# A four-layer cross-attention kernel: the scores of its two key-masked layers on 64 rows a head, without padded queries

## The chip, the cores and the metric

One Trainium2 chip, eight cores. Each core runs the same program on its own rows: a batch of four sequences, two cores a sequence. There is no traffic between cores. The metric is the device time in microseconds of the slowest core. Engines: TensorE (PE, matmuls; PEld its weight loads), VectorE (DVE), ScalarE (ACT), GpSimd (POOL), and the DMA queues, most of them fed by SyncE (SP).

## The reference

Four layers in a chain, then the result of the last. The first is a two-pass cross-attention with an MLP, the second a grouped-query attention with an additive mask. The third and fourth, cut:

```python
# layer 2: 16 heads of 16, all 256 queries of a sequence, 512 keys of the context
a = layer_norm(ctx)
Q, K, V = x @ Wq.T, a @ Wk.T, a @ Wv.T
scores = where(mask[key], Q @ K.T * 0.25, -inf)
x = x + tanh(gate) * (softmax(scores) @ V) @ Wo.T
# layer 3: 16 heads of 16, latents = x; keys are the 512 of the context and the 256 latents
kv = concat([ctx, latents]) @ kv_w + kv_b
scores = where(mask[key] or own key, q @ K.T / 16, -inf)
out = rmsnorm((softmax(scores) @ V) @ out_w + out_b + latents)
return gelu(out @ mlp_w1 + mlp_b1) @ mlp_w2 + mlp_b2 + latents
```

Each core gives out 128 of the 256 rows of its sequence, so layer 2 works on 256 queries a core (layer 3 needs them all as keys) and layer 3 on 128.

## The kernel before

All products keep fp32 accuracy: a tensor is split in a high part of fewer bits and a low rest, and three products (`mm3`: high x high, high x low, low x high) are summed. Five engine programs run side by side and wait for each other by semaphores; each engine executes in program order, so the order of the loops below is the schedule.

`key_masked_attention` is called twice, for layer 2 (`M2`, names `l2...`) and layer 3 (`M3`, names `l3...`). Its stages:

**Start.** POOL clears tiles. In layer 2, VectorE first ends layer 1's normalisation (`norm_stream`: statistics, variance plus epsilon at L2055, a root by ScalarE, Newton steps at L46 to L54, then three passes over `xs`: subtract and scale, times gamma, plus beta). Then comes the mask row (L2072).

**Chunks.** TensorE computes in turn the turned tokens, K, Q and V; ScalarE and VectorE take each from its bank in a high and a low part. SP stores the parts of K and Q to DRAM (`k_rows`, `q_rows`), 16 numbers a head, as rows high, low or high, plus a row of the mask or of ones.

**Stacks.** SP loads them back as stacks (`load_stacks`), four heads a group G, four groups: two heads a tile (`pair`), one on partitions 0 to 48, the other on 64 to 112. One product over such rows gives high x high + low x high + high x low + mask of a head. In `q_alone` the queries of a head stand alone: the tile has a copy for each half, and the rows of the other half stay at the zeros that POOL wrote. So each score product runs over all 128 rows of the array, half of which multiply by zero.

**Scores and shift.** `scores` writes queries x keys for a pair to two banks; VectorE takes the negative maximum over keys (`maxima`). `shift_rows` turns the maxima of a group, ScalarE and POOL split them in high and low, and two DMAs (`load_shift`) write them as two more rows of `q_alone`, against rows of ones that POOL wrote to `k_stack`.

**Turned scores.** `scores_turned` writes keys x queries with the shift in it, for both heads of a pair side by side, ScalarE takes the exponential to `pt`, `av` multiplies with the values (and a column of ones, for the sum), `back` turns the result, and POOL multiplies it by 1/sum into `attn`.

The loop over G = 2 to NG + 3 runs scores of group G, turned scores of G - 2, and the rest later. A group has NS = 8 slots of turned scores in layer 2 and 6 in layer 3. Banks 0 to 3 hold the scores, two pairs; banks 4 to 6 are a ring for turned scores, shift, turn back and output; bank 7 holds the products with the values. `next_weights` loads the next layer's weights after the first shift (SP, 1 MB in layer 2, 2 MB in layer 3), ScalarE and POOL split them in pieces between the slots (`high` L897, `low` L903).

Layer 1 (`masked_attention`) has the same loop with heads of 8 on 32 rows each, without padding: its scores (L1351) and turned scores (L1382) address one row group of the array, its `av` is L1393.

Of the kernel before, what the change touches and what calls it, by code (L numbers as in the profile page):

```python
# [17 lines left out]
P = 128  # L18
# [3 lines left out]
XT = Q // P  # L22
# [1554 lines left out]
class KeyMasked:  # L1577


    def __init__(self, name, own_keys, query_tiles, scale):  # L1580
# [8 lines left out]
        self.KS = 512 // (2 * self.Q)  # L1589
        self.SU = 2 * self.KU // self.KS  # L1590
        self.NS = self.SU * self.U
        self.W = 4 * D
        self.parts = -(-self.SK // 512)
        self.PW = self.SK // self.parts
        self.items = 2 * self.QT
# [13 lines left out]
ROWS_S = 3 * HD + 1  # L1609
NG = 4  # L1610


def key_masked_attention(nc, sh, L, k_src, ready, cols_dram, rows_dram, mask_dram, gate_dram, dest, next_weights, norm_dram=None):

    SK, KT, U, KU, KS, SU, NS, PW, LQT, LQ = L.SK, L.KT, L.U, L.KU, L.KS, L.SU, L.NS, L.PW, L.QT, L.Q
    BACK = NS - 3
    SHIFT = 2 if LQT > 1 else 0
    src_hi, src_lo = k_src
    gated = gate_dram is not None
    SHIFTS = 8 * LQT  # L1620
    with ExitStack() as ctx:
# [14 lines left out]
        q_alone = [sb(f"q_alone{i}", [P, 2, 2, LQ], FP32R) for i in range(4)]  # L1636
# [4 lines left out]
        mask_bias = sb("mask_bias", [1, SK])  # L1641
        ones = sb("ones", [1, LQ])
        mask_raw = sb("mask_raw", [1, S], mask_dram.dtype)
        neg_max = sb("neg_max", [P, 2, SHIFTS])
# [8 lines left out]
        k_rows = nc.dram_tensor(L.name + "_k_rows", (KD, ROWS_S * H8, SK), FP32).ap()  # L1653
        names = ("norm_loaded stats_done mv_ready var_ready root_ready rstd_steps normed norm_scaled x_ready cols_loaded small_loaded mask_loaded mask_ready mask_stored shifts_blank setup_done values_blank cols_ready gate_ready "
                 "chunk_done chunk_high chunk_used q_high q_stored0 q_stored1 k_stored0 k_stored1 "
                 "stack_loaded0 stack_loaded1 stack_loaded2 stack_loaded3 scores_done max_done shift_turned shift_high shift_copied shift_ready shift_loaded "
                 "st_done exp_done av_done av_copied back_done back_copied inv_ready back_used turn_done attn_high attn_ready out_done "
                 "bias_added result_ready")
        (norm_loaded, stats_done, mv_ready, var_ready, root_ready, rstd_steps, normed, norm_scaled, x_ready, cols_loaded, small_loaded, mask_loaded, mask_ready, mask_stored, shifts_blank, setup_done, values_blank, cols_ready, gate_ready,
         chunk_done, chunk_high, chunk_used, q_high, q_stored0, q_stored1, k_stored0, k_stored1,  # L1660
         stack_loaded0, stack_loaded1, stack_loaded2, stack_loaded3, scores_done, max_done, shift_turned, shift_high, shift_copied, shift_ready, shift_loaded,
# [8 lines left out]
        NSC = 4  # L1670
# [3 lines left out]
        s_pair = lambda n: sh.bank[n % 2][:]  # L1674


        ring, ring_index = [("shift", 0)], {}
        for G in range(2, NG + 4):
            for s in range(NS):
                if 0 <= G - 2 < NG:  # L1680
                    ring.append(("st", G - 2, s))
                if s == SHIFT and 0 <= G - 1 < NG:
                    ring.append(("shift", G - 1))
                if s == BACK and 0 <= G - 3 < NG:
                    ring.append(("back", G - 3))
        ring += [("turn", 0), ("turn", 1), ("out", 0)]
        for n, use in enumerate(ring):
            ring_index[use] = n
        t_bank = lambda use: sh.one(4 + ring_index[use] % 3)
        back_bank = lambda G: t_bank(("back", G))[:, 0:LQT * P]  # L1690
        shift_bank = lambda G: t_bank(("shift", G))[0:SHIFTS, 0:P]

        def bank_free(engine, use):
# [5 lines left out]
            if before[0] == "st":  # L1699
                engine.wait_ge(exp_done, before[1] * NS + before[2] + 1)  # L1700
            elif before[0] == "shift":
                engine.wait_ge(shift_copied, before[1] + 1)
            elif before[0] == "back":
                engine.wait_ge(back_copied, before[1] + 1)
            else:
                engine.wait_ge(attn_ready, before[1] + 1)

        unit = lambda G, u: G * U + u
# [95 lines left out]
        def _(pe):  # L1804
# [33 lines left out]
            def scores(G, i):  # L1838
# [3 lines left out]
                if i == 0:  # L1842
                    pe.wait_ge(stack_loaded[G], 64)
# [381 lines left out]
```

## Time and profile before

| | us |
|---|---|
| median of 3 runs | 620.51 (616.73, 620.51, 620.56) |
| the profiled execution | 615.44 |
| its span, slowest core (7) | 613.6 |
| spans of the other cores | 603.8 to 612.2 |
| PE, DVE, ACT, POOL busy | 485.4, 397.4, 302.4, 233.4 |
| before layer 2 | 0 to 429 |
| layer 2: start and chunks, scores of two groups, loop | 429 to 461.6, to 477.2, to 514 |
| layer 3: start and chunks, scores of two groups, loop | 514 to 543.2, to 556.6, to 594 |
| last MLP | 594 to 613.6 |

The time is read from the program's first to last instruction on the slowest core, with 1.8 us around it. A timeline row gives the start, the duration, the engine, the line and the operation; "x4" merges four of a kind, and brackets give the engine's idle time before it and what released it. A duration is from the start of execution to its end as the profiler has it, waits for a resource inside included. SPq and ACTq rows are issues of DMAs.

### The profile page before, as it was taken

How to read it: one execution, taken by the hardware profiler on the slowest of the kernel's cores; microseconds unless marked ns; L12 is line 12 of the kernel's file. 1: busy time of each engine (PE TensorE's matmuls, PEld its weight loads, DVE VectorE, ACT ScalarE, POOL GpSimd, SP SyncE). 2: the span in 40 equal slices, each digit the busy share in tenths (PEclk: the TensorE clock that was granted, in tenths of full speed). 3: DMA queues.
4: the chain of work that ended last, by engine and by line, in shares of the span. 5: the costliest groups of instructions: out<-in, count | busy, mean ns of one | idle time of the engine just before them, and what ended most of it. 6: DMA issues, size and time to landing. Idle time of an engine off the chain costs nothing. (4 is left out here: it accounts for less than half of the span.)

```text
span 613.6 us, 10571 instructions; the slowest of 8 cores (603.8 to 613.6 us)
## 1 busy us (share of the span) xinstructions
PE 485.4 (79%) x3568; PEld 384.6 (63%) x3568; DVE 397.4 (65%) x1010; ACT 302.4 (49%) x685; POOL 233.4 (38%) x314
## 2 busy tenths in 40 slices
PE   2889999999887999999767799997346884654756
PEld 2678988898776899899657644443232533633535
DVE  4779968779956977767735778852826615552225
ACT  2455647666446666567624347773200671102553
POOL 3358646565405866646900322110600045200250
PEclk9988999999999999989986899998575797676787
DMA  8811051111110111510005250000234300257000
GB/s 236 300 52 36 2 174 66 28 64 66 53 52 0 53 53 53 151 32 1 1 1 158 89 135 29 3 4 0 36 126 151 109 3 19 93 183 210 21 9 10
DMA packets 21929, 43.93 MB, mean 72 GB/s; under 512 B 3346, under 2 KB 11131, under 8 KB 21364
## 3 DMA queue, kind: packets, MB, share of 16 engines
q1 hardware_dynamic: 21820, 43.23, 22.8%
q8 instruction: 29, 0.48, 0.3%
q14 instruction: 24, 0.20, 0.1%
q10 hardware_dynamic: 56, 0.02, 0.0%
HBM read 34.98 MB, written 5.35 MB: 66 GB/s over the span
## 5 line engine op out<-in xcount | busy, mean ns | idle before, releaser
L417 POOL TENSOR_TENSOR probs<-probs,denom 128x512 f32<-128x512 f32 x64 | 66.8, 1043 | 76.8 <-DVE denom L794 76.5
L410 POOL TENSOR_TENSOR w_lo<-lent,w_hi 128x512 fp32r<-128x512 f32 x32 | 41.5, 1298 | 38.7 <-ACT w_hi L346 22.1
L783 DVE CUSTOM_DVE_ANT_0 junk<-bank,zeros,lk_logit 128x512 bf16<-128x512 f32 x64 | 47.6, 746 | 8.3 <-PE bank L35 3.1
L1521 DVE CUSTOM_DVE_ANT_0 l1masked<-bank,l1mask 128x512 f32<-128x512 f32 x64 | 41.3, 688 | 11.3 <-PE bank L1351 6.7
L564 PE MATMUL bank<-ident,probs 128*128 128x128 f32 x256 | 40.1, 280 | 10.2 <-POOL probs L417 10.2
L800 DVE TENSOR_TENSOR pt_lo<-bank,pt_hi 128x512 fp32r<-128x512 f32 x64 | 43.6, 681 | 6.9 <-ACT pt_hi L678 6.8
L667 ACT ACTIVATE probs<-bank,neg_max 128x512 f32<-128x512 f32 x64 | 44.0, 688 | 7.3 <-DVE neg_max L783 7.3
L678 ACT ACTIVATE pt_hi<-bank 128x512 fp32r<-128x512 f32 x64 | 38.2, 596 | 16.9 <-PE bank L564 16.9
L1466 ACT ACTIVATE l1pt<-bank 128x512 f32<-128x512 f32 x64 | 34.7, 595 | 15.3 <-PE bank L1382 14.8
L564 PEld LDWEIGHTS bank<-ident,probs 128*128 128x128 f32 x256 | 30.4, 143 | 17.9 <-POOL probs L417 13.8
L33 PE MATMUL bank<-pt_hi,v_hi 128*128 128x256 f32 x128 | 39.2, 306 | 0.0
L33 PE MATMUL bank<-w_hi,ctx_hi 128*128 128x256 f32 x128 | 36.8, 287 | 0.2 <-DVE k_lo L746 0.2
L643 ACT ACTIVATE k_hi<-bank,cols 128x512 fp32r<-128x512 f32 x32 | 22.0, 687 | 30.2 <-PE bank L35 30.0
L35 PE MATMUL bank<-pt_hi,v_lo 128*128 128x256 f32 x128 | 36.6, 286 | 0.0
L34 PE MATMUL bank<-pt_lo,v_hi 128*128 128x256 f32 x128 | 36.6, 286 | 0.0
L34 PE MATMUL bank<-w_lo,ctx_hi 128*128 128x256 f32 x128 | 36.4, 284 | 0.0
L35 PE MATMUL bank<-w_hi,ctx_lo 128*128 128x256 f32 x128 | 36.4, 284 | 0.0
L33 PE MATMUL bank<-k_hi,q_hi 128*128 128x512 f32 x64 | 27.8, 434 | 7.5 <-DVE q_lo L741 4.6
L792 DVE TENSOR_TENSOR denom<-total,learned_e 128x1 f32<-128x1 f32 x64 | 27.4, 429 | 8.2 <-ACT learned_e L670 8.2
L2042 DVE TENSOR_REDUCE l2neg_max<-bank 128x2 f32<-128x1024 f32 x16 | 19.1, 1223 | 19.9 <-PE bank L1848 19.9
L33 PE MATMUL bank<-ctx_hi,w_hi 128*128 128x512 f32 x64 | 26.6, 416 | 4.4 <-POOL w_lo L410 4.4
L813 DVE CUSTOM_DVE_ANT_0 lk_products<-fcraw,lent 128x128 f32<-128x128 f32 x64 | 29.7, 517 | 0.2 <-DVE wq_lk L813 0.2
(400 smaller groups left out, 1564.6 us busy)
## 6 DMA issues: line engine op xcount, KB each, us to landing
lent<-in_kv_dram SPq DMA_DIRECT2D x16, 512.0 KB, 3.8
fcraw<-in_wq_dram SPq DMA_DIRECT2D x10, 256.0 KB, 6.6
l3k_stack<-l_k_rows SPq DMA_DIRECT2D x8, 294.0 KB
lent<-in_lk_dram SPq DMA_DIRECT2D x2, 1024.0 KB, 9.5
wo_raw<-in_wo_dram SPq DMA_DIRECT2D x1, 2048.0 KB, 21.3
wo_raw<-in_wo_dram SPq DMA_DIRECT2D x8, 256.0 KB, 3.9
fcraw<-in_fc_dram SPq DMA_DIRECT2D x2, 1024.0 KB, 8.0
fcraw<-in_l_w_dram SPq DMA_DIRECT2D x2, 1024.0 KB, 6.5
```

What stands on the lines that cost most here:

```text
L33: pe.matmul(out, lh, rh, start=start, stop=False, **kw)
L34: pe.matmul(out, lh, rl, start=False, stop=False, **kw)
L35: return pe.matmul(out, ll, rh, start=False, stop=stop, **kw)
L410: pool.tensor_tensor(w_lo[:, p % 2, at:at + 2], raw, w_hi[:, p % 2, at:at + 2].bitcast(FP32), ALU.subtract).then_inc(w_split, 1)
L417: pool.tensor_tensor(probs[:, g % RING, :], probs[:, g % RING, :], denom[:, at].broadcast_to([P, S]), ALU.mult)\
L564: last = pe.transpose(t_bank(g)[:, s * P:(s + 1) * P], probs[:, g % RING, s * P:(s + 1) * P], sh.ident[:])
L667: act.activation(probs[:, g % RING, :], s_bank(g), ACT.Exp, bias=neg_max[:, at], scale=SC0, accum_out=total[:, at]).then_inc(exp_ready, 1)
L678: act.activation(pt_hi[:, u % 2, :, g % QT * P:(g % QT + 1) * P], t_bank(g).rearrange("p (s q) -> p s q", s=ST), ACT.Copy).then_inc(pt_hig ...
L783: dve.tensor_tensor_reduce(out=junk[:, g % 2, :], in0=s_bank(g), in1=zeros[:].broadcast_to([P, S]), scale=-SC0, scalar=lk_logit[:, qt, h:h ...
L800: dve.tensor_tensor(pt_lo[:, u % 2, :, part], t_bank(g).rearrange("p (s q) -> p s q", s=ST), pt_hi[:, u % 2, :, part].bitcast(FP32), ALU.s ...
L1466: act.activation(pt[n % 2][:, g, :, :], t_bank(("st", G, s)).rearrange("p (s q) -> p s q", s=2), ACT.Exp).then_inc(exp_done, 1)
L1521: dve.tensor_tensor_reduce(out=masked[:, n % 2:n % 2 + 1, :], in0=s_bank(n).rearrange("p (c k) -> p c k", c=1), in1=mask[:, qt:qt + 1, :], ...
```

## The change

It touches `KeyMasked` and `key_masked_attention` alone.

- `q_alone` becomes `q_stack`: one copy of the queries, no zeros. Score products address 64 partitions (`rows_of`), so they name half of the array, and the two heads of a pair go to different banks, one product after the other in the program.
- The two rows of ones for the shift come with the keys from DRAM (`ROWS_K` = 51), from `key_rows`, so POOL's memsets of `q_alone`, `k_stack` and `neg_max` go, and two small stores a layer are added.
- A step is two slots (both halves). Maxima are taken a bank at a time: 512 columns in layer 2; in layer 3 two of 512 and one of 2 x 256 for each half, and a small one over the parts.
- Banks: 0 to 2 scores, 3, 5 and 6 a ring for turned scores, 4 shift and turn back, 7 products with the values.
- Products with the values come one key tile a step in layer 2 and two in layer 3, ahead of the step's scores and turned scores; `back` and what follows it come a group later in program order.
- `idle_products` (128x512 products that nobody reads): ten after the chunks, two after each step of the first two groups, four after them.
- `norm_stream` has two passes a tile of fused operations instead of three, the first ahead of the root.

```diff
+        self.SU = query_tiles
+        self.steps = self.SU * self.U
+        self.NS = 2 * self.steps
...
-        q_alone = [sb(f"q_alone{i}", [P, 2, 2, LQ], FP32R) for i in range(4)]
+        q_stack = [sb(f"q_stack{i}", [P, 2, LQ], FP32R) for i in range(4)]
...
-        s_pair = lambda n: sh.bank[n % 2][:]
+        s_bank = lambda n: sh.one(n % 3)
+        small_bank = sh.one(4)
+        t_bank = lambda use: sh.one((3, 5, 6)[ring_index[use] % 3])
...
-                sp.dma_start(k_rows[kk:kk + 1, 3 * HD * H8:, :], mask_bias[:].rearrange("b (o k) -> b o k", o=1).broadcast_to([1, H8, SK])).then_inc(mask_stored, 16)
+                for first, n in ((0, 1), (1, 2)):
+                    at = (3 * HD + first) * H8
+                    sp.dma_start(k_rows[kk:kk + 1, at:at + n * H8, :], key_rows[:, first:first + 1, :].broadcast_to([1, n * H8, SK])).then_inc(mask_stored, 16)
...
-            pool.memset(ones[:], 1.0).then_inc(mask_ready, 1)
-            pool.memset(neg_max[:], 0.0).then_inc(shifts_blank, 1)
-            for i in range(4):
-                pool.memset(q_alone[i][:].bitcast(FP32), 0.0).then_inc(setup_done, 1)
-                pool.memset(k_stack[i][:].bitcast(FP32), 1.0).then_inc(setup_done, 1)
+            pool.memset(key_rows[:, 1:3, :], 1.0).then_inc(mask_ready, 1)
...
-                if 0 <= G - 3 < NG:
-                    done = G - 3
+                if 0 <= G - 4 < NG:
+                    done = G - 4
...
+            def scores_turned(G, step):
+                for half in range(2):
+                    bank_free(pe, ("st", G, 2 * step + half))
+                pairs = (step % 2,) if SU == 2 else (0, 1)
+                for pair in pairs:
+                    for k in range(KU):
+                        for half in range(2):
+                            at = slice((step // SU * KU + k) * P, (step // SU * KU + k + 1) * P)
+                            to = k * LQ if SU == 2 else (pair * KU + k) * LQ
+                            last = pe.matmul(t_bank(("st", G, 2 * step + half))[:, to:to + LQ], k_stack[G][rows_of(half, ROWS_K), pair, at],
+                                             q_stack[G][rows_of(half, ROWS_K), pair, :], start=True, stop=True)
...
             for n in range(N_CHUNKS):
                 chunk(n)
-            for n in range(2 * L.items):
-                scores(n // L.items, n % L.items)
-                if n == L.items:
+            idle_products(pe, sh, sh.one(3), 10)
+            for n in range(2 * STEPS):
+                scores(n // STEPS, n % STEPS)
+                idle_products(pe, sh, sh.one(3), 2)
+                if n == STEPS + 1:
                     shift_rows(0)
+            idle_products(pe, sh, sh.one(3), 4)
...
+                for step in range(STEPS):
+                    for x in products_due((G - 2) * STEPS + step):
+                        av(*x)
+                    if step == 1 and G - 1 < NG:
+                        shift_rows(G - 1)
+                    if G < NG:
+                        scores(G, step)
+                    if G - 2 < NG:
+                        scores_turned(G - 2, step)
+                if G - 3 >= 0:
+                    back(G - 3)
...
+                dve.wait_ge(norm_loaded, 16)
+                for t in range(XT):
+                    dve.scalar_tensor_tensor(sh.xs[:, t, :], sh.xs[:, t, :], mv[:, t, 0:1], norm_rows[:, 0:D], ALU.subtract, ALU.mult).then_inc(norm_scaled, 1)
                 dve.wait_ge(root_ready, 1)
                 inverse_root(dve, rstd_steps, 0, rstd[:], var[:], root[:], newton[:])
                 for t in range(XT):
-                    dve.tensor_scalar(sh.xs[:, t, :], sh.xs[:, t, :], mv[:, t, 0:1], rstd[:, t:t + 1], ALU.subtract, ALU.mult).then_inc(normed, 1)
...
-                    dve.tensor_tensor(sh.xs[:, t, :], sh.xs[:, t, :], norm_rows[:, 0:D], ALU.mult).then_inc(norm_scaled, 1)
...
-                    dve.tensor_tensor(sh.xs[:, t, :], sh.xs[:, t, :], norm_rows[:, D:2 * D], ALU.add).then_inc(x_ready, 1)
+                    dve.scalar_tensor_tensor(sh.xs[:, t, :], sh.xs[:, t, :], rstd[:, t:t + 1], norm_rows[:, D:2 * D], ALU.mult, ALU.add).then_inc(x_ready, 1)
```

POOL at the start of layer 2, before and after (`-` and `+`):

```order
-L1776 MEMSET l2mask_bias 1x512
-L1777 MEMSET l2ones 1x256
-L1778 MEMSET l2neg_max 128x32
-L1780 MEMSET l2q_alone 128x1024
-L1781 MEMSET l2k_stack 128x1024
-L1780 MEMSET l2q_alone 128x1024
-L1781 MEMSET l2k_stack 128x1024
-L1780 MEMSET l2q_alone 128x1024
-L1781 MEMSET l2k_stack 128x1024
-L1780 MEMSET l2q_alone 128x1024
-L1781 MEMSET l2k_stack 128x1024
-L1782 MEMSET l2values 128x2048
```

```order
+L1764 MEMSET l2key_rows 1x512
+L1765 MEMSET l2key_rows 1x1024
+L1766 MEMSET l2values 128x2048
+L1768 MEMSET l2values 128x64
+L1774 TENSOR_TENSOR l2shift_lo<-l2shift_full,l2shift_hi 8x128 x3
```

The eight large memsets and `neg_max` are gone, and the row of ones has grown to 2 x 512.

TensorE in the loop of layer 2, a stretch of G = 2 and 3, before (L1848 scores, L1874 turned scores, L1883 products with the values, L1864 shift):

```order
L1874 MATMUL bank<-l2q_alone,l2k_stack 128x512 x2
L1848 MATMUL bank<-l2k_stack,l2q_alone 128x512 x2
L1883 MATMUL bank<-l2pt,l2values 32x256 x8
L1874 MATMUL bank<-l2q_alone,l2k_stack 128x512 x2
L1848 MATMUL bank<-l2k_stack,l2q_alone 128x512 x2
L1874 MATMUL bank<-l2q_alone,l2k_stack 128x512 x2
L1848 MATMUL bank<-l2k_stack,l2q_alone 128x512 x2
L1883 MATMUL bank<-l2pt,l2values 32x256 x8
L1864 MATMUL bank<-ident,l2neg_max 16x128
```

and after (L1839 scores, L1869 turned scores, L1879 products with the values, L1855 shift):

```order
+L1839 MATMUL bank<-l2k_stack,l2q_stack 128x512 x2
+L1869 MATMUL bank<-l2q_stack,l2k_stack 128x256 x4
+L1879 MATMUL bank<-l2pt,l2values 32x256 x4
+L1839 MATMUL bank<-l2k_stack,l2q_stack 128x512 x2
+L1869 MATMUL bank<-l2q_stack,l2k_stack 128x256 x4
+L1879 MATMUL bank<-l2pt,l2values 32x256 x4
+L1839 MATMUL bank<-l2k_stack,l2q_stack 128x512 x2
+L1869 MATMUL bank<-l2q_stack,l2k_stack 128x256 x4
+L1879 MATMUL bank<-l2pt,l2values 32x256 x4
+L1855 MATMUL bank<-ident,l2neg_max 8x128
```

Two slots of turned scores with 512 columns are now four products of 256, two a half, and the products with the values stand singly in every step.

POOL in layer 3, from the last shift to the end, before:

```order
-L1790 TENSOR_TENSOR l3shift_lo<-l3shift_full,l3shift_hi 8x128
-L1796 TENSOR_TENSOR l3attn<-l3back_sb,l3inv 128x64
-L903 TENSOR_TENSOR last_lo<-fcraw,fchi 128x512 x2
-L1796 TENSOR_TENSOR l3attn<-l3back_sb,l3inv 128x64
-L903 TENSOR_TENSOR last_lo<-fcraw,fchi 128x512 x2
-L1796 TENSOR_TENSOR l3attn<-l3back_sb,l3inv 128x64
-L903 TENSOR_TENSOR last_lo<-fcraw,fchi 128x512 x2
```

and after:

```order
+L1780 TENSOR_TENSOR l3attn<-l3back_sb,l3inv 128x64
+L903 TENSOR_TENSOR last_lo<-fcraw,fchi 128x512 x2
+L1780 TENSOR_TENSOR l3attn<-l3back_sb,l3inv 128x64
+L903 TENSOR_TENSOR last_lo<-fcraw,fchi 128x512 x2
+L1780 TENSOR_TENSOR l3attn<-l3back_sb,l3inv 128x64
+L903 TENSOR_TENSOR last_lo<-fcraw,fchi 128x512 x2
+L1780 TENSOR_TENSOR l3attn<-l3back_sb,l3inv 128x64
```

The last `attn` stood ahead of the last two weight pieces and stands behind them now.

## Rows read from the trace of the kernel before

**Rows 1.** Timeline, start of layer 2: start us, us, engine line op out<-in xcount
```profile
429.97 0.52 POOL L1776 MEMSET l2mask_bias<- 1x512 f32 x1 [6.57 <-POOLq L67]
...
430.30 0.38 SPq L1741 DMA_DIRECT2D l2norm_rows<-in_l_norm_dram  x1
...
430.75 0.94 POOL L1780 MEMSET l2q_alone<- 128x1024 f32 x1
...
431.02 8.70 DVE L2055 TENSOR_SCALAR l2var<-l2mv 128x2 f32<-128x2 f32 x1
...
437.89 1.79 POOL L1782 MEMSET l2values<- 128x2048 f32 x1
...
440.98 0.74 DVE L2059 TENSOR_SCALAR xs<-xs,l2mv,l2rstd 128x256 f32<-128x256 f32 x2
...
443.11 1.11 PE L1815 MATMUL bank<-ident,xs 128*128 128x128 f32 x4 [10.20 <-DVE xs L2066]
```

**Rows 2.** DMA issues, start of layer 2: KB each, median us to landing
```profile
l2norm_rows<-in_l_norm_dram SPq DMA_DIRECT2D x1, 256.0 KB, 5.8
```

**Rows 3.** Core 1, the tile norm_rows of layer 2: time to landing
```profile
DMA to landing us min/median/max: 3.3/3.3/3.3
```

**Rows 4.** Timeline, start of layer 3
```profile
514.56 0.73 POOL L1776 MEMSET l3mask_bias<- 1x768 f32 x1 [6.72 <-POOLq L67]
...
516.11 9.38 DVE L2072 TENSOR_SCALAR l3mask_bias<-l3mask_raw 1x512 f32<-1x512 int32 x1 [2.59 <-DMA l3mask_raw<-in_l_mask_dram]
...
522.57 2.65 POOL L1782 MEMSET l3values<- 128x3072 f32 x1
...
525.52 0.68 SPq L1748 DMA_DIRECT2D l_q_rows<-l3ones  x1
...
526.23 0.47 PE L33 MATMUL bank<-l3x_t_hi,fclo 128*128 128x128 f32 x1 [9.12 <-DVE l3x_t_lo L2013]
```

**Rows 5.** Timeline, layer 2: first scores, shift, first and second group, last exponential
```profile
461.61 2.07 PE L1848 MATMUL bank<-l2k_stack,l2q_alone 128*128 128x512 f32 x4 [10.12 <-DMA l2q_alone<-l_q_rows]
...
467.97 0.61 PE L1864 MATMUL bank<-ident,l2neg_max 128*16 128x128 f32 x2
...
477.09 0.40 SPq L889 DMA_DIRECT2D fcraw<-in_l_w_dram  x1
...
477.21 0.76 PE L1874 MATMUL bank<-l2q_alone,l2k_stack 128*128 128x512 f32 x1 [4.93 <-DMA l2q_alone<-l2shift_lo]
...
484.38 0.73 PE L1874 MATMUL bank<-l2q_alone,l2k_stack 128*128 128x512 f32 x2
...
503.59 0.60 ACT L1959 ACTIVATE l2pt<-bank 128x512 f32<-128x512 f32 x1 [0.76 <-PE bank L1874]
```

**Rows 6.** Groups by line and form, layers 2 and 3, maxima: busy us, mean ns
```profile
L2042 DVE TENSOR_REDUCE l2neg_max<-bank 128x2 f32<-128x1024 f32 x16 | 19.1, 1223 | 19.9 <-PE bank L1848 19.9
...
L2046 DVE TENSOR_REDUCE l3neg_max<-bank 128x1 f32<-128x768 f32 x16 | 14.6, 953 | 23.0 <-PE bank L1855 23.0
```

**Rows 7.** Timeline, one step of layer 1's loop
```profile
395.58 0.64 PE L1393 MATMUL bank<-l1pt,l1values 128*32 128x256 f32 x8
...
396.75 0.50 PE L1351 MATMUL bank<-l1k_stack,l1q_stack 32*128 32x512 f32 x2
...
396.75 0.50 PE L1382 MATMUL bank<-l1q_stack,l1k_stack 32*128 32x256 f32 x4
```

**Rows 8.** Timeline, layer 3: first and second group, end of the layer
```profile
556.64 0.76 PE L1874 MATMUL bank<-l3q_alone,l3k_stack 128*128 128x256 f32 x2 [5.25 <-DMA l3q_alone<-l3shift_lo]
...
570.77 0.80 PE L1874 MATMUL bank<-l3q_alone,l3k_stack 128*128 128x256 f32 x2 [5.71 <-DMA l3q_alone<-l3shift_lo]
...
588.04 1.08 ACT L1959 ACTIVATE l3pt<-bank 128x512 f32<-128x512 f32 x2 [0.60 <-PE bank L1883]
...
591.17 0.38 POOL L1796 TENSOR_TENSOR l3attn<-l3back_sb,l3inv 128x64 f32<-128x64 f32 x1 [0.18 <-DVE l3inv L2095]
591.52 2.49 POOL L903 TENSOR_TENSOR last_lo<-fcraw,fchi 128x512 fp32r<-128x512 f32 x2
```

More of the change, by code:

```diff
@@ L1669, in key_masked_attention @@
         NSM = 1 + gated
-        NSC = 4
         av_bank = sh.one(7)[:, 0:LQ]
         c_bank = lambda n: sh.one(4 + n % 4)
-        s_pair = lambda n: sh.bank[n % 2][:]
[L1677 to L1691, printed above, removed]
+        s_bank = lambda n: sh.one(n % 3)
+        small_bank = sh.one(4)
+        back_bank = small_bank[:, 0:LQT * P]
+        shift_bank = small_bank[0:SHIFTS, 0:P]
+        ring = [("st", G, s) for G in range(NG) for s in range(NS)] + [("turn", 0), ("turn", 1), ("out", 0)]
+        ring_index = {use: n for n, use in enumerate(ring)}
+        t_bank = lambda use: sh.one((3, 5, 6)[ring_index[use] % 3])
         def bank_free(engine, use):
@@ L1700, in bank_free, with products_due @@
                 engine.wait_ge(exp_done, before[1] * NS + before[2] + 1)
[L1701 to L1704, printed above, removed]
             else:
                 engine.wait_ge(attn_ready, before[1] + 1)
-        unit = lambda G, u: G * U + u
-        av_slots = {SU * (u + 1) + 2: u for u in range(U)}
-        item_slots = {i * NS // L.items: i for i in range(L.items)}
+        unit_of = lambda G, step: G * L.U + step // SU
+        rows_of = lambda half, n: slice(half * 64, half * 64 + n)
+        queries_of = lambda step: (step // 2, step % 2)
+        def products_due(now):
+            lag = {i: 3 + i if SU == 2 else 2 + i // KU for i in range(KT)}
+            return [(G, i) for G in range(NG) for i in range(KT) if G * STEPS + lag[i] == now]
+        last_product = STEPS + (2 if SU == 2 else 1)
         def key_tile(t, n=1):
@@ L1721, in load_shift @@
             row = ROWS_S + n
-            queue.dma_start(q_alone[G][row:row + 65:64, :, :, :].bitcast(FP32), shift[n][:].bitcast(FP32)).then_inc(shift_loaded, 16)
+            queue.dma_start(q_stack[G][row:row + 65:64, :, :].bitcast(FP32), shift[n][:].bitcast(FP32)).then_inc(shift_loaded, 16)
         @block.sync
@@ L1784, in _ @@
             pool.memset(values[:, :, :, HD:HD + 1], 1.0).then_inc(values_blank, 1)
-            for G in range(NG + 3):
+            for G in range(NG + 4):
                 if 0 <= G - 1 < NG:
@@ L1836, in chunk, with scores @@
                 last.then_inc(chunk_done, 1)
[L1838 to L1842 removed]
+            def scores(G, step):
+                if step == 0:
                     pe.wait_ge(stack_loaded[G], 64)
[L1844 to L1857 removed]
```

206 lines of the change are left out of this document (93 added, 113 removed).

## The prediction

> **What bounds the kernel now.** I first set the spans of the cores beside the page's slices: all eight cores run the same program on their own rows, and core 7, the slowest, is the one profiled. Its last 185 of 613.6 us are the two key-masked layers and the last MLP. I then read the timeline where the two layers start, since the slices show TensorE idle there while VectorE looks busy.
>
> At the start of layer 2 [rows 1] VectorE reaches a TENSOR_SCALAR on 128x2 numbers at 431.02 and is listed with it for 8.70 us, to 439.72. Two numbers a partition are not 8.70 us of work. POOL clears tiles from 429.97 on: eight memsets of 0.94 us from 430.75, then `values` from 437.89 to 439.68. The small instruction ends 0.04 us after that last large memset. All that follows (root, Newton steps, four passes over the tokens, the turn at 443.11) waits for it; the turn had waited 10.20 us. Layer 3 repeats it [rows 4]: a TENSOR_SCALAR on one partition runs 9.38 us, from 516.11 to 525.49, and POOL's `values` memset ends at 525.22. TensorE stands 9.12 us before 526.23.
>
> The first scores of layer 2 start at 461.61, released by the loads of the stacks, and the first turned scores at 477.21 wait 4.93 us for the DMA of the low part of the shift [rows 5]. The group loop then runs from 477.21 to the last exponential's end at 504.19. In layer 3 two waits for the same DMA stand out, at 556.64 and 570.77 [rows 8]; between them lie 14.13 us for one group of four heads, and two loads of the last MLP's weights are in the queue.
>
> **The change, part by part.** *1. No zeroed queries, layer 2.* The eight memsets and the one of `neg_max` go; one of 1x1024 takes the place of 1x256. By the slope of POOL's rows (128x1024 in 0.94, 128x2048 in 1.79 [rows 1]) it costs about 0.9. POOL then clears from 429.97 for 0.5 + 0.9 + 1.8 = 3.2 us and ends at 433.1; if the small instruction still waits for all of it, it ends at 433.1 instead of 439.72. The next thing late is new: the two fused passes need `norm_rows` now at once, and its load is issued at 430.30 and lands 5.8 us later, at 436.1 [rows 1, 2]. From there: two fused passes of about 0.4 (two plain ones take 0.74), the Newton steps (root and steps took 1.26 between 439.72 and 440.98; I take 1.1), two more passes: 436.1 + 0.8 + 1.1 + 0.8 = 438.8, against 443.0. Gain **4.1**. On core 1 the same load lands in 3.3 us [rows 3]; there the chain starts at 433.6 and the gain is 6.7. The slowest core sets the time, so I take 4.1 and keep 6.7 for the range.
>
> *2. The same, layer 3.* POOL's memsets before `values` shrink from 8.0 us (514.56 to 522.57 [rows 4]) to 0.7 + 1.4, and `values` takes 2.65: the end moves from 525.22 to 519.2, a gain of 6.05. On SP's queue six small stores of constants replace four, at some 0.65 each [rows 4]; in layer 2 they lie in SP's wait for the queries, in layer 3 I count 0.4. Net **5.65**.
>
> The Trainium skill (SBUF — State Buffer, Who interferes with whom) says that a `tensor_scalar` in its two-port mode and a GpSimd instruction shut each other out of a shared port pair for one whole instruction. The stretch agrees that the two engines exclude each other, but the wait here spans nine memsets, not one. If VectorE got in at the first boundary, layer 3 would gain 8.7 instead of 6.05 and the sum would be 2.65 lower.
>
> *3. The first two groups' scores.* A maximum covers 1024 columns in 1223 ns in layer 2 and 768 in 953 ns in layer 3 [rows 6], which is 1.055 ns a column plus 143; 512 columns take 683. Two of those replace one of 1223: +0.14 a pair, 16 pairs, of which half lie in the loop. Each step also gets two unread 512-column products and TensorE is at half clock here (four 512-column products in 2.07 us [rows 5]): per step 0.43 + 2 x 0.43 + about 0.4 of turn-round is 1.7 us, more than VectorE's 1.37. The first shift, now behind six steps instead of five pairs, leaves TensorE some 9 us after the first score, before 6.36 (461.61 to 467.97 [rows 5]). Most of those 2.6 us are covered: the shift's DMA landed 477.21, while the stacks of the next groups were loading on the same engines. Below: 0; above: 2.6. I take a cost of **1.0** in layer 2 and **0.7** in layer 3. The ten unread products lie in the wait for the stacks, 10.12 us [rows 5], and cost nothing.
>
> *4. The loop of layer 2.* Layer 1 already runs with one row group a head, and its rows price a step [rows 7]: the products with the values start at 395.58 and last 0.64 (0.43 of issue, 0.21 to the end); scores and turned scores of different row groups are listed in the same 0.50 us. On 64 rows only two products fit side by side, so scores and turned scores follow one another: 0.43 + 0.21 + 0.21 + 0.21 + 0.21 of turn-round = 1.28 us a step, against two exponentials at 1.08 [rows 8]. The first group can't shorten: its successor's shift waits behind a load of 1 MB issued at 477.09, and 484.38 - 477.21 = 7.17 is that load's time. The second and third take 4 x 1.28 plus 0.6 for the shift, 0.6 for the turn back: 6.4 each; the fourth, without scores and shift, 5.3. Sum 25.3 against 26.98: gain **1.7**. Bounds: 0 (all steps as before) and 3.5 (VectorE's 8 x 0.683 as the only limit).
>
> *5. The loop of layer 3.* The 14.13 us stay: they are the loads of 2 MB ahead of the shift, and putting scores of the third group before the turned scores of the first moves work inside them. The other three groups took 589.12 - 570.77 = 18.35. Three steps of 0.43 + 0.21 + 0.21 + 0.43 + 0.21 = 1.49 plus 1.1 for shift and turn back make 5.6, the last less the scores 5.0, and 0.8 until the first exponential: 17.0. Gain **1.35** (-1 to 2.5).
>
> *6. POOL at the end of layer 3.* The last group's products with 1/sum stand now behind the last two weight pieces. Before, they ran at 591.17, 2.05 us after the last exponential (589.12); the pieces, 2 x 1.25 us [rows 8], can start 0.65 after it and end 3.2 after it. Nobody hides it, since the output product waits for POOL: cost **1.15**.
>
> Sum: -4.1 - 5.65 + 1.0 + 0.7 - 1.7 - 1.35 + 1.15 = **-9.95 us**. The profiled execution took 615.44 us, so 605.5. The three runs have their median at 620.51, 5.1 above it; on that footing the forecast is **610.5 us**.
>
> **Rivals.** *A, the stalls shrink more.* VectorE gets in between two memsets (2.65), and `norm_rows` lands in 3.3 us on the slowest core (2.6): 610.5 - 5 = 605. For it: seven microseconds of core 7's start rest on one load. Against: nine boundaries that VectorE did not use.
>
> *B, the stalls go but the loops grow.* TensorE changes its tile shape twice in every step. Before, 484.38 begins a new shape right behind products with the values. If a change costs 0.4 rather than 0.2, the 28 steps lose 2 x 0.2 x 28 = 11 us and the time is 621.5: no difference. It becomes slower by over 1% when a step takes (9.95 + 6.2)/28 = 0.58 more than my 1.28, about 1.9 us; for that the two halves of the array must also run one after the other (+0.43): 28 x 0.83 = 23 us, time 634. Against it: layer 1's six products in 0.50 us.
>
> The Trainium skill (TensorEngine Tiling (Array Packing), Tiling Modes, Key Properties) says that changing the tiling mode, not just the tile, drains the array. That is the mechanism of B, and layer 1's 0.21 us from the last issue to the next shape is what it costs there.
>
> *C, the gain is eaten by DMA.* Both layers start earlier, but the loads behind them take as long as they like: if the first shift lands 2.6 later in each layer and the third part of the start (2 us) goes to slower loads, 610.5 + 5.5 = 616, within 1%.
>
> **How the numbers follow.** Forecast (606.5 to 614.3) 0.55, A or more 0.20, C 0.15, B flat 0.05, B slower 0.05. Faster by over 1% (below 614.3; about what a measurement of this kernel can tell) 0.75, same 0.20, slower 0.05. From A's bound to C's: 602 to 616.5.
>
> **What would show it.** The TENSOR_SCALAR of layer 2 ends 2 to 3 us after it starts, and the next pass waits for `norm_rows`; the one in layer 3 takes about 3 us. The turn of layer 2 comes 9.0 us after its first memset (before 13.1). From the first to the second group's turned scores still 7 and 14 us. A step of the later groups near 1.3 us. POOL's last product starts 3.2 us after the last exponential. The prediction is wrong if the small instructions still take 8 us, or if a step takes 1.7.

## The result, and the profile after

The changed kernel is slower: its ratio to the kernel before is 1.040 (95% interval 1.034 to 1.045). Its profiled execution took 642.0 us (span 640.2, core 2) against 615.4 (span 613.6, core 7). The forecast was 610.5 us, with 5 chances in 100 for slower. (Some executions of all kernels here show one die disturbed; they are left out of the ratios.)

The span splits at four events of each layer: SP's first instruction of the stage, the first scores, the first exponential, and the end of the last one. In us:

| stretch | before | after | difference |
|---|---|---|---|
| up to layer 2 | 429.96 | 431.80 | +1.8 |
| layer 2: start to first scores | 31.65 | 27.70 | -4.0 |
| first scores to first exponential | 16.40 | 20.44 | +4.0 |
| to the end of the last exponential | 26.18 | 30.21 | +4.0 |
| between the layers | 10.37 | 10.35 | 0 |
| layer 3: start to first scores | 28.65 | 28.57 | -0.1 |
| first scores to first exponential | 14.23 | 30.51 | +16.3 |
| to the end of the last exponential | 31.68 | 33.78 | +2.1 |
| rest | 24.5 | 26.8 | +2.4 |

They add up to the 26.6 us between the spans. The start of layer 2 after the change (timeline; what [rows 1] showed of before):

```profile
431.81 0.52 POOL L1764 MEMSET l2key_rows<- 1x512 f32 x1 [6.44 <-POOLq L67]
...
432.27 0.95 POOL L1765 MEMSET l2key_rows<- 1x1024 f32 x1
...
432.85 2.15 DVE L2055 TENSOR_SCALAR l2var<-l2mv 128x2 f32<-128x2 f32 x1
433.17 1.79 POOL L1766 MEMSET l2values<- 128x2048 f32 x1
...
435.73 0.88 DVE L2058 SCALAR_TENSOR_TENSOR xs<-xs,l2mv,l2norm_rows 128x256 f32<-128x256 f32 x2 [0.74 <-DMA l2norm_rows<-in_l_norm_dram]
...
438.44 1.11 PE L1799 MATMUL bank<-ident,xs 128*128 128x128 f32 x4 [5.00 <-DVE xs L2063]
```

The small instruction takes 2.15 us instead of 8.70, and then the load of `norm_rows` is late. In layer 3 (against [rows 4]) the TENSOR_SCALAR of 9.38 takes 2.77. Both still end after the last large memset (by 0.04 and 0.3 us). So the stalls went as foreseen. What came behind did not. Timeline of layer 2 from the loads of the stacks, and of layer 3 at its first groups (against [rows 5] and [rows 8]):

```profile
449.23 0.25 SPq L1720 DMA_DIRECT2D l2k_stack<-l_k_rows  x1
...
452.30 3.15 SPq L1748 DMA_DIRECT2D l_q_rows<-l2q_hi  x2
...
459.50 0.80 PE L1839 MATMUL bank<-l2k_stack,l2q_stack 49*128 49x512 f32 x2 [9.96 <-DMA l2q_stack<-l_q_rows]
460.23 1.22 PE L41 MATMUL bank<-ctx_hi 128*128 128x512 f32 x2
...
461.38 0.79 PE L1839 MATMUL bank<-l2k_stack,l2q_stack 49*128 49x512 f32 x2
```

```profile
537.73 0.25 SPq L1720 DMA_DIRECT2D l3k_stack<-l_k_rows  x1
...
549.07 0.80 PE L1839 MATMUL bank<-l3k_stack,l3q_stack 49*128 49x512 f32 x2 [8.98 <-DMA l3q_stack<-l_q_rows]
...
557.70 0.79 PE L1839 MATMUL bank<-l3k_stack,l3q_stack 49*128 49x512 f32 x2 [2.94 <-DMA l3q_stack<-l_q_rows]
...
561.16 0.25 SPq L1720 DMA_DIRECT2D l3k_stack<-l_k_rows  x1
...
578.04 0.79 PE L1839 MATMUL bank<-l3k_stack,l3q_stack 49*128 49x512 f32 x2 [12.42 <-issue]
...
578.60 0.98 PE L1869 MATMUL bank<-l3q_stack,l3k_stack 51*128 51x128 f32 x8
...
587.61 0.80 PE L1839 MATMUL bank<-l3k_stack,l3q_stack 49*128 49x512 f32 x2 [2.55 <-DMA l3q_stack<-l_q_rows]
...
591.67 1.12 PE L1869 MATMUL bank<-l3q_stack,l3k_stack 51*128 51x128 f32 x8 [3.27 <-DMA l3q_stack<-l3shift_lo]
```

From the issue of the stacks' loads to the first scores it takes 10.3 us in layer 2 and 11.3 in layer 3; before, 8.1 and 8.4. Of layer 3's two pairs of groups the second pair's loads leave at 561.16 and the first turned scores come at 578.60. Just ahead of them TensorE stands for 12.42 us, before the scores of the third group, which the new order puts first. ("issue" in its bracket means that the profile names no releaser.) By the semaphores in the trace the first shift had landed at 569.53 and the third group's stacks landed at 577.95, so the first turned scores waited 8.4 us for loads that they don't read (4.6 to 8.5 us on the eight cores). The only thing in these loads that changed is their height: 51 rows of `k_rows` instead of 49. (A wait put down to the queries' load is one for four loads, two of them of keys.)

The other new thing is the clock. Before, the mean granted clock of the two loops on the profiled core was 0.93 and 0.79; now (windows over the two loops; columns: stretch, its length, busy time of each engine, granted clock, DMA share, GB/s):

```profile
479.90:510.10 30.20, 27.18 (x200) 12.76 (x198) 11.67 (x21) 20.91 (x45) 7.41 (x11) 0.64 0.16 46
579.60:613.40 33.80, 27.72 (x287) 19.58 (x285) 8.58 (x18) 17.69 (x39) 8.55 (x11) 0.50 0.08 28
```

0.50 is the lower level, 1.2 GHz. So there were two suspects, slow loads (theory D) and the clock (theory C), and a third in the unread products behind each step of the first scores (theory I): 1.22 of 1.87 us a step.

### The profile page after: what moved, and what is told of

It is laid out like the page before. It is cut to its first block and busy times, and to the rows that moved or that the text cites. A ratio compares the mean times of both kernels' runs of the same rounds, so it can differ in the third digit from the quotient of the medians.

```text
span 640.2 us, 10882 instructions; the slowest of 8 cores (630.0 to 640.2 us)
## 1 busy us (share of the span) xinstructions
PE 514.0 (80%) x3704; PEld 400.4 (63%) x3704; DVE 387.1 (60%) x1036; ACT 302.8 (47%) x685; POOL 220.8 (34%) x296
## 5 line engine op out<-in xcount | busy, mean ns | idle before, releaser
L783 DVE CUSTOM_DVE_ANT_0 junk<-bank,zeros,lk_logit 128x512 bf16<-128x512 f32 x64 | 47.6, 745 | 8.6 <-PE bank L35 4.2
L564 PE MATMUL bank<-ident,probs 128*128 128x128 f32 x256 | 40.1, 280 | 10.2 <-POOL probs L417 10.2
L564 PEld LDWEIGHTS bank<-ident,probs 128*128 128x128 f32 x256 | 30.4, 143 | 17.7 <-POOL probs L417 13.8
L2038 DVE TENSOR_REDUCE l2neg_max<-bank 128x1 f32<-128x512 f32 x32 | 20.6, 686 | 28.3 <-PE bank L1839 28.3
L41 PE MATMUL bank<-ctx_hi 128*128 128x512 f32 x84 | 34.0, 531 | 0.0
L792 DVE TENSOR_TENSOR denom<-total,learned_e 128x1 f32<-128x1 f32 x64 | 27.4, 428 | 8.0 <-ACT learned_e L670 8.0
L2040 DVE TENSOR_REDUCE l3neg_parts<-bank 128x1 f32<-128x512 f32 x16 | 10.3, 685 | 35.7 <-PE bank L1839 35.7
```

The lines of the kernel that those rows point to most:

```text
L564: last = pe.transpose(t_bank(g)[:, s * P:(s + 1) * P], probs[:, g % RING, s * P:(s + 1) * P], sh.ident[:])
L783: dve.tensor_tensor_reduce(out=junk[:, g % 2, :], in0=s_bank(g), in1=zeros[:].broadcast_to([P, S]), scale=-SC0, scalar=lk_logit[:, qt, h:h ...
```

## The experiments

Ratios are to the kernel before, run beside them on the same chip; the time from loads to scores, and so on, is that of each run's profiled core.

**1. The loads in 48 and 3 rows.** In the changed kernel:

```diff
-sp.dma_start(k_stack[G][half*64 : half*64 + ROWS_K], ...)   # 51 rows
+for r0, r1 in ((0, 3 * HD), (3 * HD, ROWS_K)):               # 48 and 3
+    sp.dma_start(k_stack[G][half*64 + r0 : half*64 + r1], ...[r0:r1, ...])
-pe.wait_ge(stack_loaded[G], 64)
+pe.wait_ge(stack_loaded[G], 96)
```

> The changed kernel (642.0 us profiled) with each load of k_stack in two DMAs, 48 rows and 3 rows, instead of one of 51. Theory D (a load of 51 rows is moved by few of the 16 DMA engines and so takes longer than one of 49 or 48): the first scores of layer 2 come 8 us or less after the loads are issued (10.3 in the changed kernel), those of layer 3 8 us or less (11.3), the first turned scores of layer 3 come 6 us or more earlier in the stage (58.1 us after its start in the changed kernel), and the kernel takes 628 to 634 us. Theory C alone (half-array products keep TensorE at half clock; DMA hidden): the loads are no shorter or their time is lost again in PE's waits, 640 to 644 us.

Measured: 0.987 (0.983 to 0.992), 5 per cent below the changed kernel, more than the 1 to 2 per cent expected. Loads to first scores: 5.9 us in layer 2, 7.1 in layer 3. First scores to first exponential in layer 3: 17.7 instead of 30.5. The loop of layer 2 went from 30.2 to 22.1 us with no edit in it, and its clock from 0.64 to 0.99. Why the clock rose is not shown: on core 7 of the same execution that loop stayed at 0.69 and took 27.7 us.

**2. The kernel before with 51-row loads.** Its two rows of ones now come from DRAM with the keys, which takes two small stores more a layer; nothing else.

```diff
-sp.dma_start(k_stack[G][half*64 : half*64 + ROWS_S], ...)   # 49 rows
+sp.dma_start(k_stack[G][half*64 : half*64 + ROWS_K], ...)   # 51 rows
```

> The kernel before with nothing changed but the two rows of ones, which now come with the loads of k_stack (51 rows instead of 49, from DRAM), as in the changed kernel. Theory D: it loses what the changed kernel lost to its loads, 1.5 to 3 us ahead of the first scores of each layer and 4 us or more at the first shift of layer 3: +8 to +14 us. Rival (4 per cent more rows, 4 per cent more time): +1 us or less.

Measured: 1.053 (1.049 to 1.057), +33 us where 8 to 14 were expected. Two rows more a load, in a kernel that has nothing else of the change, cost more than the whole change did. Where it goes: loads to scores 9.4 and 11.2 us, the loop of layer 2 31.8 instead of 26.2, that of layer 3 40.5 instead of 31.7, where the stacks of the later groups come late. In the old order the first turned scores need not wait for the third group's stacks; the scores of that group do, right behind them:

```profile
580.38 0.77 PE L1876 MATMUL bank<-l3q_alone,l3k_stack 128*128 128x256 f32 x2 [6.39 <-DMA l3q_alone<-l3shift_lo]
588.18 1.65 PE L1857 MATMUL bank<-l3k_stack,l3q_alone 128*128 128x384 f32 x4 [7.03 <-DMA l3q_alone<-l_q_rows]
```

**3. 52 rows instead of 51.** One unread row of ones more, in the same single DMA.

```diff
-for first, n in ((0, 1), (1, 2)):        # mask row, two rows of ones in k_rows
+for first, n in ((0, 1), (1, 3)):        # three of them; the load takes 52 rows
```

> The changed kernel with loads of k_stack of 52 rows instead of 51: one row of ones more, unread, in the same single DMA. Theory D' (the number of rows decides over how many DMA engines a load is spread, and 52 divides by 13 where 51 divides by no number up to 16 but 3): though it moves 2 per cent more, layer 2's first scores follow their loads by 7 us or less (10.3 in the changed kernel), and the time is within 1 per cent of the kernel with loads of 48 and 3 rows, 0.98 to 1.00 of the kernel before. Rival (the loads are slow for their number of rows or bytes, or since the two rows of ones are gathered from far apart): as slow as the changed kernel or slower, 1.04 of the kernel before.

Measured: 610.6 and 617.1 us beside 615.8 to 622.6 of the kernel before, so 0.99 to 1.00, from two executions and with no interval; the rival asked for 1.04. Loads to scores 6.5 and 7.7 us, first scores to first exponential in layer 3 16.6. More bytes and fewer microseconds: neither bytes nor row count makes the 51-row load slow. The slowest core is 8 us behind the next, its loop of layer 2 being at 0.54 of the clock (rows at the end). Windows over the loads of layer 3, in the order changed kernel (51 rows), kernel before with 51 rows, 52 rows, and 48 and 3 rows:

```profile
537.00:549.00 12.00, 3.09 (x17) 2.32 (x15) 0.91 (x3) 0.00 (x0) 0.00 (x0) 0.74 0.28 93
```

```profile
573.00:581.00 8.00, 1.61 (x5) 1.00 (x4) 1.82 (x2) 0.00 (x0) 0.40 (x1) 0.71 0.20 62
```

```profile
535.00:543.00 8.00, 0.00 (x0) 0.00 (x0) 0.00 (x0) 0.00 (x0) 0.00 (x0) 0.66 0.64 164
```

```profile
524.00:531.00 7.00, 2.77 (x14) 2.00 (x13) 0.76 (x2) 0.00 (x0) 0.00 (x0) 0.92 0.72 167
```

With 51 rows the 16 DMA engines are busy for a share of 0.20 to 0.28, with 52 or 48 rows 0.64 to 0.72. The load was not slow on its engines, it used few of them.

The Trainium skill (DMA: Bandwidth & Descriptors, Why a DMA increments its semaphore by 16 and not by 1) says on how many engines a DMA runs: the largest number up to 16 that divides the slowest dimension of both its sides. The traces agree: by that rule 51 rows run on 3 engines (3/16 is 0.19, beside the measured 0.20), 52 on 13, 48 on 16. They also count the engines: the semaphore of a group's stacks is counted up 24 times by its four loads with 51 rows, 32 times with 49 (the kernel before), 44 times with 52, and 56 times by the six loads with 48 and 3. Each is the sum of the engines by that rule (the two loads of queries have 49 rows, so 7) and one more for each load on fewer than 16.

**4. 48 and 1 rows in the kernel before.**

```diff
-sp.dma_start(k_stack[G][half*64 : half*64 + ROWS_S], ...)   # 49 rows
+for r0, r1 in ((0, 3 * HD), (3 * HD, ROWS_S)): ...           # 48 and 1
```

> The kernel before with each load of k_stack as 48 rows and 1 row instead of one of 49 (which divides by 7). Theory D': its loads, too, get shorter: first scores 6 us after the loads (8.1 and 8.4), first exponential of layer 3 2 us earlier, in all 3 to 8 us less, 0.985 to 0.995 of the kernel before. Rival (seven DMA engines a load are enough, as several loads run side by side): no difference.

Measured: 0.991 (0.986 to 0.996); loads to scores 6.1 and 7.3 us (before 8.1 and 8.4). The loads of 49 rows had a smaller form of the same fault (7 engines by the rule). Theory D holds in both kernels and both ways.

**5. Without the unread products, with slow loads and with mended ones.** In both, this line goes:

```diff
 scores(n // STEPS, n % STEPS)
-idle_products(pe, sh, sh.one(3), 2)
```

> The changed kernel without the two unread products behind each step of the first two groups' scores (the ten and the four around them stay). My prediction priced them at under 1 us a layer. Theory I (they are on the path: 1.22 of 1.87 us a step at half clock): the first shift comes 3 us earlier in each layer, and the kernel is 3 to 6 us faster where the loads of the next groups don't hide it. Theory C in the form that they keep the clock up: the granted clock of the loops falls below the 0.63 and 0.50 of the changed kernel and it gets slower. Rival (the shift is hidden behind the loads of the stacks): no difference.

> The changed kernel with loads of 48 and 3 rows (0.987 of the kernel before) and without the two unread products behind each step of the first scores. With the 51-row loads their removal was worth nothing, as the loads lay over them. Theory I (now they are on the path): from the first scores to the first exponential 2 to 4 us less in each layer (18.5 and 17.7 us with them), 3 to 7 us in all. Rival 1 (the shift still waits for the next groups' loads): nothing. Rival 2 (they bring the clock to full speed for the loop of layer 2, 0.98 there): that loop falls back to half clock and takes 26 to 30 us instead of 22.1.

Measured: 1.047 (1.043 to 1.052) with the 51-row loads, 0.982 (0.970 to 0.994) with loads of 48 and 3. In the first the first exponential comes 1 us earlier on the profiled core (47.1 and 58.1 us after the start of layers 2 and 3, 48.1 and 59.1 with them), but no earlier by the medians of the eight cores (47.8 and 57.2, with them 47.6 and 55.9): the loads lie over them. In the second it comes 3.0 us earlier in layer 2, as expected, and is level in layer 3, which was not (by the medians 2.0 and 0.9 earlier). But the loop of layer 2 then stays at a lower clock on seven of eight cores (0.59 to 0.80, 25.1 to 29.4 us; with the products 0.93 or more on seven of eight). So they cost 3 us ahead of the loop and give back 3 to 7 in it, on most cores. Theory I and both its rivals were each right somewhere, and the time can't tell the two kernels apart.

**6. Warming layer 3.** Two unread full-array products ahead of each step of turned scores.

```diff
 bank_free(pe, ("st", G, 2 * step + half))
+if LQT == 1:
+    idle_products(pe, sh, t_bank(("st", G, 2 * step)), 2)
```

> The changed kernel with loads of 48 and 3 rows, and two unread full-array products of 512 columns more ahead of each of layer 3's twelve steps of turned scores. There the granted clock stays at 0.50 although TensorE is listed busy for 4.00 of 4 us. Theory C (products of 51 rows don't bring the clock up, full-array ones do, as in the kernel before, where it rises to 1.00 in the second group): the clock goes to 1.00 within the loop and the loop of layer 3 stays at 29.9 us or less in spite of 24 products more, 26 to 29 us. Rival (the clock has nothing to do with the rows): it stays at 0.50 and the loop takes up to 0.86 us a step more, 36 to 40 us.

Measured: 1.010 (1.005 to 1.014), and the loop of layer 3 takes 41.6 us on every core, all at 0.50:

```profile
550.90:592.50 41.60, 41.36 (x309) 25.16 (x307) 8.00 (x17) 17.66 (x39) 8.54 (x11) 0.50 0.13 46
```

TensorE is listed busy 41.36 of 41.60 us and stays at the lower level, and the loop is longer than even the rival's 36 to 40. Extra full-array products bought nothing: theory C in that form falls.

**7. All 128 rows in layer 3's products.** Heads get mixed, and the stacks are zeroed ahead (behind the mask row); number, columns and order stay.

```diff
-rows_of = lambda half, n: slice(half * 64, half * 64 + n)
+rows_of = lambda half, n: slice(0, P) if LQT == 1 else slice(half * 64, half * 64 + n)
```

> Which part of the computation it changes: in layer 3 the products of scores and turned scores run over all 128 rows instead of 49 or 51, so that each mixes two heads; their number, columns and order stay those of the changed kernel with loads of 48 and 3 rows. The stacks of layer 3 are zeroed ahead of their loads, behind the mask row. Theory C, second form (it is the number of rows of the loop's products that leaves layer 3's loop at 0.50 on all eight cores, and extra products don't help): the clock goes to 1.00 in that loop as in the kernel before, and the loop takes 24 to 30 us (29.9 with 51 rows at 0.50). Rival (many short products in a loop that is never idle keep the clock at 0.50, whatever their rows): it stays at 0.50 on all cores and the loop takes 36 us or more, as the two halves can't run side by side.

Measured: 0.992 (0.988 to 0.996). On five of eight cores the clock rises to 1.00 inside the loop, which takes 28.1 to 29.2 us; on three it stays at 0.50 and takes 38.7. Core 3, the stretch ahead of the rise and behind it:

```profile
538.00:552.00 14.00, 14.00 (x91) 11.27 (x90) 5.36 (x10) 5.59 (x13) 1.51 (x3) 0.50 0.37 126
552.00:566.00 14.00, 13.56 (x198) 11.03 (x197) 2.64 (x8) 11.00 (x24) 6.64 (x8) 1.00 0.01 3
```

With 51 rows no core did so: in seven kernels, 56 cores, the mean clock of this loop is 0.50 to 0.53. The height of the products does bear on the clock here, in one profiled execution, though it isn't all that does, since three cores of the full-height kernel stayed down. Whether by the rows themselves, or since two products of full height can't run side by side, the run doesn't separate.

**8. The memsets alone.** The kernel before, with POOL's eight big memsets and that of `values` behind VectorE's mask row:

```diff
 pool.memset(neg_max[:], 0.0).then_inc(shifts_blank, 1)
+pool.wait_ge(mask_ready, 3)
 for i in range(4):
```

> The kernel before with one wait added: POOL starts its eight big memsets only when VectorE has written the mask row, so that VectorE's small operations come first. It tests the first two terms of my prediction without the rest of the change. If VectorE's small operations wait for POOL's stream: they end 2 to 3 us after their start (8.70 and 9.38 before), 4 us less in layer 2 and 6 less in layer 3, 606 to 611 us against 615 to 620, less what POOL's memsets now cost VectorE in the chunks behind. Rival (the time only moves, since the memsets now hold VectorE's later operations): no difference.

Measured: 0.977 (0.972 to 0.983). One line, and 2.3 per cent against the 1.6 of my whole sum. The first scores come 6.6 us earlier in layer 2 (25.1 after the start) and 8.2 in layer 3 (20.5), more than the 4 and 6 expected. Its timeline in layer 2:

```profile
431.98 0.17 DVE L2056 TENSOR_SCALAR l2var<-l2mv 128x2 f32<-128x2 f32 x1
...
434.50 0.76 DVE L2064 TENSOR_TENSOR xs<-xs,l2norm_rows 128x256 f32<-128x256 f32 x2 [0.30 <-DMA l2norm_rows<-in_l_norm_dram]
...
436.31 0.96 POOL L1781 MEMSET l2q_alone<- 128x1024 f32 x1 [4.54 <-DVE l2mask_bias L2073]
```

With nothing of POOL's beside it the instruction takes 0.17 us (8.70 before, 2.15 in the changed kernel). The memsets, moved into the chunks, lie beside VectorE's work; the longest of it next to them in layer 3 is a TENSOR_SCALAR on 128x2 of 1.44 us.

**9. What can be put together.** Full-array products with the deferred memsets, the fused norm and all stack loads split at 48; the changed kernel with all loads split and `values` deferred; and layer 2 by the second with layer 3 by the first.

```diff
+pool.wait_ge(mask_ready, 3)                          # ahead of the big memsets
+for r0, r1 in ((0, 3 * HD), (3 * HD, ROWS_S)): ...   # keys and queries
-pe.wait_ge(stack_loaded[G], 64)
+pe.wait_ge(stack_loaded[G], 128)
```

> The kernel before, its order and full-array products kept, with four things: POOL's big memsets behind the mask row, the two passes of the norm fused as in the change, and the loads of keys and of queries in 48 and 1 rows. If the gains add up (deferred memsets 0.977, key loads 0.991 of the kernel before): 0.965 to 0.970, 596 to 600 us. If the first exponential of each layer is bound by something else by now: 0.975, as with the memsets alone.

> The changed kernel with its loads mended (keys 48 and 3 rows, queries 48 and 1) and the memset of the values behind the mask row too, so that VectorE's two small operations and the first pass of layer 3 come first. Against 0.987 with the key loads alone: layer 2 ready 1 us earlier, layer 3 2 to 3 us, query loads 0 to 1 us a layer: 0.978 to 0.983 of the kernel before. If the values memset now holds VectorE in the chunks: no gain, 0.987.

> Layer 2 by the changed scheme with all its loads mended (its loop took 22.1 us at full clock on six of eight cores, 26 with full-array products), layer 3 by the scheme of before (full-array products, which bring the clock to 1.00 in its second group), both with the memsets behind the mask row. Against 0.974 with full-array products in both layers: layer 2 from its start to the last exponential 64.2 us instead of 66.7, so 2.5 us less, 0.968 to 0.972. Rival (some core's loop of layer 2 stays at half clock, 25 to 31 us, and sets the time): 0.974 or more.

Measured: 0.974 (0.969 to 0.979), 0.986 (0.979 to 0.994), and 0.972 (0.966 to 0.979; 598 us). The first and the third beat both kernels and can't be told apart, nor from the 0.977 of run 8 with its one line. The gains of runs 4 and 8 would give 0.968 together; the first falls short of that and of the 0.965 to 0.970 expected, if at all, by an edit that doesn't pay there: by its trace the fused passes wait 2.2 us for `norm_rows`, so that the turn of layer 2 comes 6.2 us after the stage's start, where the plain passes of run 8 reached it in 5.1. The second gained nothing over run 1, where 0.978 to 0.983 was expected. In the third the loop of layer 2 takes 22.1 us on seven cores and that of layer 3 27.4 to 31.2, as in their parents.

## Why the prediction was wrong

The step that failed is a cost that the sum put at nothing. Under *5* I wrote "The 14.13 us stay: they are the loads of 2 MB ahead of the shift", and rival C priced DMA at 2 to 2.6 us a place. I counted the stacks' loads as unchanged, while the diff makes each of them 51 rows instead of 49. That moved them from 7 to 3 DMA engines by the skill's rule, and cost the changed kernel 5 per cent (runs 1 and 3). By its bytes, which is how I would have priced it, the edit is 4 per cent of a load.

The same paragraph holds a second step that failed: "putting scores of the third group before the turned scores of the first moves work inside them". That is free while the third group's stacks land before the first shift, as with mended loads (3.2 us before it on the profiled core). In the changed kernel they land 8.4 us behind it, and in the kernel before they had landed 2.2 us behind it, where nothing ahead of the first exponential waited for them. Of the 16.3 us that layer 3 lost between first scores and first exponential, 8.4 are this wait; most of the rest is the shift, which landed 20.5 us after the first scores (before 13.3). No run has the old order in the changed kernel, so this split is read from the trace alone. By the prediction's own terms:

- **1 (layer 2's memsets, -4.1).** Right in mechanism, too small in size. The small instruction ended at 435.0, 3.2 us after the stage's start (forecast 3.1), and `norm_rows` was late next, but by less: it was there 3.6 us after its issue, not 5.8, and the turn came 6.6 us after the start, not 9.0. The stacks' loads left 6.2 us earlier in the stage; being slower, they took 2.2 of that, so that the first scores come 4.0 earlier, near the forecast by luck.
- **2 (layer 3's, -5.65).** The stall shrank by 6.0 (the mask row is ready 4.9 us after the start, before 10.9). But "in layer 3 I count 0.4" for SP's stores was wrong: the six stores of constants took 3.8 us, the four before 2.7, and the stores behind them were slower too. From the mask row to the stacks' loads 12.3 us now, 9.3 before, and single issues of stores take up to 2.12. Only 3.0 reached the loads, and the slower loads took them.
- **3 (first scores, +1.0 and +0.7).** Step length near (1.87, forecast 1.7), but six steps of 1.7 are 10.2 us and not "some 9"; the first shift left 11.2 us after the first scores of layer 2. In the changed kernel the slow loads cover it. With mended loads this stretch takes 2.1 and 3.4 us more than before, so the term was too small. That the unread products also help the clock of the next loop (run 5) was not in it.
- **4 (loop of layer 2, -1.7).** Its step of 1.28 was right at full clock: with mended loads steps take 1.38 with scores and 1.25 without, and the loop 22.1 us, 4.1 less than before. It was too timid there since "the first group can't shorten" was wrong: it took 5.6 us instead of 7.17. The changed kernel lost it: half clock makes the step 2.16, over the 1.9 from which rival B decides, though not by B's mechanism. Both levels stand in one loop of the changed kernel (timeline, layer 2, a step apart at half clock, then at full clock without scores):

```profile
493.30 0.79 PE L1839 MATMUL bank<-l2k_stack,l2q_stack 49*128 49x512 f32 x2
...
495.46 0.79 PE L1839 MATMUL bank<-l2k_stack,l2q_stack 49*128 49x512 f32 x2
...
506.07 0.50 PE L1869 MATMUL bank<-l2q_stack,l2k_stack 51*128 51x256 f32 x4 [0.18 <-ACT l2pt L1958]
...
507.32 0.50 PE L1869 MATMUL bank<-l2q_stack,l2k_stack 51*128 51x256 f32 x4 [0.18 <-ACT l2pt L1958]
```

- **5 (loop of layer 3, -1.35).** Wrong in the step. I took 1.49; at 0.50 it is 2.5 with scores and 2.05 without. My rows of layer 1 were at full clock, and nothing in the sum asked whether the new loop would reach it. Nor did the 14.13 us stay: from the first to the second group's turned scores it is 13.1 in the changed kernel and 9.3 with mended loads, so that there the loop is 1.8 us shorter than before even at half clock.
- **6 (POOL's tail, +1.15).** Right in mechanism, near in size: `l3attn` starts 3.5 us after the last exponential, before 2.05, so +1.45:

```profile
614.43 2.48 POOL L903 TENSOR_TENSOR last_lo<-fcraw,fchi 128x512 fp32r<-128x512 f32 x2
...
616.87 0.47 POOL L1780 TENSOR_TENSOR l3attn<-l3back_sb,l3inv 128x64 f32<-128x64 f32 x1
```

**The rivals.** B, the only slower one, had tile shapes as its cause. Run 1 speaks against it: 1.25 us a step at full clock with two changes of shape in each. C had the right resource, at 5.5 us where it was 32 (1.040 against 0.987 with mended loads). Half of A came: `norm_rows` was early, but VectorE still did not get in between two memsets. (The range starts at 602, while A's own sum is 605; the 3 us between are not worked out.) With mended loads the forecast would have held, 0.987 of 620.5 being 612.5, but by errors that cancel: the first scores of the two layers cost 5.5 us instead of 1.7 and layer 3's start gave some 2.5 instead of 5.65, while layer 2's start and loop gave 9.7 instead of 5.8 and loads shorter than before another 3.5.

What stays open: why layer 3's loop stays at 0.50 with 51 rows, or within 0.03 of it; run 7 shows that the rows matter, not how. Why layer 2's loop reaches full clock on some cores and not on others. And about 1 us of the +2.4 in the rest of the span.

## What to carry to other kernels

When a diff changes the shape of a DMA, even by two rows, factor the number of rows before pricing it by bytes: 48 and 3 rows in two DMAs, or 52 in one, beat 51 in one by 4 to 5 per cent of this kernel. When a diff moves work ahead of a wait, ask what that work waits for itself. Before pricing a loop by rows at full clock, ask for the price at half clock as well, and let the range hold both. And before rebuilding a stage to shorten its clearing, try to move the clearing: one wait on POOL gave 2.3 per cent.

## What the hardware showed unexpectedly

- Two rows more in the height of one kind of load cost 5.3 per cent of the kernel (run 2), at a DMA share of 0.20 while TensorE waits.
- The same loop with the same instructions takes 22.1 or 31.0 us on two cores of one execution, at a granted clock of 1.00 and 0.54. Layer 2's loop on cores 0 and 5 of the 52-row kernel:

```profile
473.10:495.20 22.10, 19.05 (x198) 9.58 (x196) 11.56 (x21) 20.30 (x45) 7.42 (x11) 1.00 0.05 19
```

```profile
473.90:504.90 31.00, 30.02 (x200) 13.74 (x198) 11.88 (x21) 21.11 (x45) 7.40 (x11) 0.54 0.06 24
```

- TensorE listed as busy for 41.36 of 41.60 us can stay at 1.2 GHz throughout (run 6).
- VectorE's TENSOR_SCALAR on 128x2 numbers takes 0.17 us alone, 2.15 beside two memsets, and 8.70 beside nine, where it ended 0.04 us after the last.
